# A Runge-Kutta step whose sums are opened in PSUM by VectorE instead of by identity matmuls

### Which function is being tuned?

```python
def _derivative(q, p, drive, coupling, bias):
    i_couple = jnp.tanh(q) @ coupling.T
    dq = q - q ** 3 / 3.0 - p + drive + i_couple + bias
    dp = EPSILON * (q + ALPHA - BETA * p)
    return (dq, dp)

def _rk4_step(q, p, drive, coupling, bias):
    dq1, dp1 = _derivative(q, p, drive, coupling, bias)
    dq2, dp2 = _derivative(q + 0.5 * DT * dq1, p + 0.5 * DT * dp1, drive, coupling, bias)
    dq3, dp3 = _derivative(q + 0.5 * DT * dq2, p + 0.5 * DT * dp2, drive, coupling, bias)
    dq4, dp4 = _derivative(q + DT * dq3, p + DT * dp3, drive, coupling, bias)
    q_next = q + DT / 6.0 * (dq1 + 2 * dq2 + 2 * dq3 + dq4)
    p_next = p + DT / 6.0 * (dp1 + 2 * dp2 + 2 * dp3 + dp4)
    return (jnp.clip(q_next, -CLAMP, CLAMP), jnp.clip(p_next, -CLAMP, CLAMP))
```

### What was edited?

Two of the tiles that TensorE added with a plain identity (y1, y2 and z for the second, third and fourth sum) were the last of a series of mixes, one was the only one. Now VectorE writes the last mix straight into the bank pair, and TensorE adds to what stands there. The eight PSUM tensors become one tensor of eight banks, so that one VectorE instruction can write both banks of a pair. The q2 term of the fourth sum goes from a VectorE mix to a scaled-identity product. VectorE's first mix of the fourth sum now stands ahead of the second mix of the third. Once before the first step, TensorE opens banks 2 and 3 with an identity product.

```diff
-        bank = [ctx.enter_context(nc.psum_tensor(f"bank{i}", [P, 512], F32)) for i in range(8)]
+        banks = ctx.enter_context(nc.psum_tensor("banks", [P, 8, 512], F32))
+        bank = [banks[:, i, :] for i in range(8)]
...
                 couple(t, 0, even)
                 pe.wait_ge(y1_ready.sem, y1_ready.at(t, 1))
-                add_tile(odd, ident[:, :], net["y1"], True)
                 add_tile(odd, q0_ident, q_of[0], False)
                 couple(t, 1, odd)
                 pe.wait_ge(y2_ready.sem, y2_ready.at(t, 2))
-                add_tile(even, ident[:, :], net["y2"], True)
                 add_tile(even, q1_ident, q_of[1], False)
                 couple(t, 2, even)
-                pe.wait_ge(z_ready3.sem, z_ready3.at(t, 4))
-                add_tile(odd, ident[:, :], net["z"], True)
+                pe.wait_ge(z_ready3.sem, z_ready3.at(t, 3))
+                add_tile(odd, q2_ident, q_of[2], False)
                 if t > 0:
                     turn_out(t - 1)
                 couple(t, 3, odd)
 
-            pe.wait_ge(consts3.sem, 3)
+            pe.wait_ge(consts3.sem, 4)
             pe.wait_ge(kept_in.sem, 16)
+            for j in range(C):
+                last = mm(bank[2 + j][:, 0:B], ident[:, :], ident[:, :], start=True, stop=True)
+            last.then_inc(opened.sem, 1)
             open_step(0)
...
+            act.activation(q2_ident, ident[:, :], ACT.Copy, scale=EXTRA[3]["q2"]).then_inc(consts3.sem, 1)
...
+            def pair_of(k):
+
+                return banks[:, k:k + C, 0:B]
...
-                mix(net["y1"], p0, EXTRA[1]["p0"], x_now, y1_ready)
                 mix(net["y2"], p0, EXTRA[2]["p0"], x_now, y2_ready)
+                if t > 0:
+                    dve.wait_ge(q_raw_ready.sem, q_raw_ready.at(t - 1, C))
+                mix(pair_of(2), p0, EXTRA[1]["p0"], x_now, y1_ready)
                 cubed(t, 0)
                 raised(t, 0)
 
                 dve.wait_ge(y2_ready.sem, y2_ready.at(t, 1))
-                mix(net["y2"], q_of[0], EXTRA[2]["q0"], net["y2"], y2_ready)
                 mix(z_sum, p0, EXTRA[3]["p0"], x_now, z_ready3)
+                dve.wait_ge(q_ready.sem, q_ready.at(t, 2 * C))
+                mix(pair_of(0), q_of[0], EXTRA[2]["q0"], net["y2"], y2_ready)
                 cubed(t, 1)
                 dve.wait_ge(z_ready3.sem, z_ready3.at(t, 1))
                 mix(z_sum, q_of[0], EXTRA[3]["q0"], z_sum, z_ready3)
                 raised(t, 1)
 
                 dve.wait_ge(z_ready3.sem, z_ready3.at(t, 2))
-                mix(z_sum, q_of[1], EXTRA[3]["q1"], z_sum, z_ready3)
+                dve.wait_ge(q_ready.sem, q_ready.at(t, 3 * C))
+                mix(pair_of(2), q_of[1], EXTRA[3]["q1"], z_sum, z_ready3)
                 cubed(t, 2)
-                dve.wait_ge(q_ready.sem, q_ready.at(t, 3 * C))
-                dve.wait_ge(z_ready3.sem, z_ready3.at(t, 3))
-                mix(z, q_of[2], EXTRA[3]["q2"], z_sum, z_ready3)
                 raised(t, 2)
...
+            dve.wait_ge(opened.sem, 1)
             for t in range(T):
                 net_step(t, t % 2)
```

More of the change, by code:

```diff
@@ L393, in build @@
         drive_of = (net["drive0"], net["drive1"])
-        q0_ident, q1_ident, minus_ident = view("q0_ident", 7424, P), view("q1_ident", 7552, P), view("minus_ident", 7680, P)
+        q0_ident, q1_ident, minus_ident, q2_ident = (view(n, 7424 + P * k, P) for k, n in enumerate(("q0_ident", "q1_ident", "minus_ident", "q2_ident")))
         assert 1024 + 256 * len(names) <= 7424
@@ L462, in build @@
         p_ready, p_raw_ready, p_scaled_ready, q_scaled_ready = (sem(n, k) for n, k in (("p_ready", 1), ("p_raw_ready", 1), ("p_scaled_ready", 1), ("q_scaled_ready", 3)))
-        y1_ready, y2_ready, z_ready3 = (sem(n, k) for n, k in (("y1_ready", 1), ("y2_ready", 2), ("z_ready3", 4)))
+        y1_ready, y2_ready, z_ready3 = (sem(n, k) for n, k in (("y1_ready", 1), ("y2_ready", 2), ("z_ready3", 3)))
+        opened = sem("opened")
         p_sum_ready = sem("p_sum_ready", 3)
@@ L1777, in net_step @@
             def net_step(t, par):
-                x_now, p0, z, p_sum = drive_of[par], net["p0"], net["z"], net["p_sum"]
+                x_now, p0, p_sum = drive_of[par], net["p0"], net["p_sum"]
                 z_sum = z_bank[:, 0:C * B].rearrange("p (c b) -> p c b", c=C)
```

### What did one profiled run look like?

The page is one execution under the profiler, slowest core; times in us unless marked ns, Lnnn a source line. Parts: engine busy times, 40 slices in busy tenths (PEclk is TensorE's granted clock), DMA queues, the critical chain, the costliest instruction groups (busy, mean ns, idle before and its releaser), DMA issues.

```text
span 1866.4 us, 36855 instructions
## 1 busy us (share of the span) xinstructions
PE 1759.2 (94%) x15111; PEld 1470.0 (79%) x15111; DVE 1188.9 (64%) x2671; ACT 847.3 (45%) x1852; POOL 386.1 (21%) x276
## 2 busy tenths in 40 slices
PE   8999899899999999999999999999999965799998
PEld 7999788678778877877887788778778853699998
DVE  3444344475856756684676677476746656688887
ACT  3355453354345335434543443454344321377776
POOL 0156200040013004000400310040022004133333
PEclk9999999999999999999999999999999986799999
DMA  8068544243243324334332433333233200000000
GB/s 322 0 251 313 225 149 146 78 171 134 70 158 136 136 68 181 114 114 159 115 135 89 161 136 114 120 129 136 91 140 132 91 9 1 1 19 18 21 19 21
DMA packets 43615, 215.71 MB, mean 116 GB/s; under 512 B 4332, under 2 KB 12232, under 8 KB 22472
## 3 DMA queue, kind: packets, MB, share of 16 engines
q1 hardware_dynamic: 43136, 213.40, 31.2%
q10 hardware_dynamic: 328, 0.18, 0.0%
HBM read 188.01 MB, written 25.56 MB: 114 GB/s over the span
## 4 chain that ended last, share of the span: by engine, by line
PE 66%; DVE 13%; issue 9%; POOL 5%; ACT 4%; DMA 2%; SPq 0%; POOLq 0%; ACTq 0%; DVEq 0%
PE bank L848 24%; PE bank L914 14%; PE bank L897 6%; DVE arena L1568 4%; PE bank L787 4%; PE bank L777 4%; POOL arena L724 2%; PE bank L991 2%; PE bank L938 2%; PE bank L888 2%; PE bank L838 2%; PE bank L983 1%; PE bank L1016 1%; PE bank L1007 1%; PE bank L827 1%
## 5 line engine op out<-in xcount | busy, mean ns | idle before, releaser
L848 PE MATMUL bank<-xm_high,w_ring 128*128 128x512 f32 x1024 | 337.9, 401 | 8.6 <-DVE xm_low L1595 4.2
L1222 ACT ACTIVATE arena<-bank,col 128x512 f32<-128x512 f32 x256 | 173.9, 689 | 308.5 <-PE bank L848 308.4
L848 PEld LDWEIGHTS bank<-xm_high,w_ring 128*128 128x128 f32 x1024 | 194.2, 190 | 55.2 <-ACT arena L1222 5.4
L671 POOL TENSOR_TENSOR rstd<-spread,minus_half 128x4 f32<-128x4 f32 x24 | 24.3, 1012 | 949.1 <-DVE spread L1504 749.4
L848 PE MATMUL bank<-xm_low,w_ring 128*128 128x512 f32 x512 | 201.1, 393 | 0.0
L671 POOL TENSOR_TENSOR rstd<-ss,minus_half 128x32 f32<-128x32 f32 x32 | 172.8, 5429 | 111.1 <-DVE ss L1601 111.1
L914 PE MATMUL bank<-split,w_out 128*128 128x512 f32 x768 | 190.0, 398 | 0.2 <-issue 0.2
L1568 DVE STREAM_TRANSPOSE arena<-arena 32x512 f32<-32x512 f32 x256 | 179.9, 703 | 4.9
L914 PEld LDWEIGHTS bank<-split,w_out 128*128 128x128 f32 x768 | 140.1, 188 | 35.9 <-issue 6.8
L848 PE MATMUL bank<-w_ring,xm_high 128*128 128x512 f32 x512 | 161.4, 396 | 0.0
L1222 ACT ACTIVATE arena<-bank 128x512 f32<-128x512 f32 x176 | 103.7, 594 | 123.3 <-PE bank L848 78.1
(11 more groups left out here) (157 smaller groups left out, 3200.2 us busy)
## 6 DMA issues: line engine op xcount, KB each, us to landing
w_ring<-w_parts SPq DMA_DIRECT2D x128, 1024.0 KB, 6.0
w_out<-w_parts SPq DMA_DIRECT2D x32, 1024.0 KB, 4.8
w_parts<-split SPq DMA_DIRECT2D x40, 512.0 KB, 3.5
arena<-in_L_cond_qkv_w SPq DMA_DIRECT2D x12, 512.0 KB, 11.0
arena<-in_x SPq DMA_DIRECT2D x4, 1024.0 KB, 8.6
out_x<-arena SPq DMA_DIRECT2D x32, 128.0 KB, 1.7
arena<-in_L_cond_out_w SPq DMA_DIRECT2D x1, 2048.0 KB, 9.9
arena<-in_L_cond_ffn_w SPq DMA_DIRECT2D x4, 512.0 KB, 7.4
```

The source lines that it names most:

```text
L671: pool.tensor_tensor(dst, src, minus_half[:, 0:n], ALU.pow).then_inc(dst_ready.sem, 1)
L848: last = mm(ps[:, :], narrow(c, n), wide(c, w), start=((c, n, w) == (0, 0, 0)), stop=((c, n, w) == last_pass))
L1222: act.activation(dst, ps[:, 0:width], func, **kw).then_inc(ring.emptied_sem["act"], 1)
```

### How fast was the old version?

| | |
|---|---|
| time, median of 3 runs | 1867.19 us (1866.4 to 1868.18) |
| profiled execution, its own time | 1868.17 us |
| its span | 1866.4 us |
| TensorE, VectorE, ScalarE, GpSimd busy, whole span | 94%, 64%, 45%, 21% |
| 1700 to 1850 us (inside the network stage): TensorE, VectorE, ScalarE, GpSimd busy of 150 us | 146.32, 132.01, 106.27, 55.02 |
| granted TensorE clock there | 1.00 |
| 1600 to 1622 us (just ahead of and into it): TensorE busy of 22 us, granted clock | 14.10, 0.61 |
| weight loads of eight coupling matmuls, at 1616.71 and at 1703.80 us | 1.83 and 0.97 us |

### What was expected?

The bound was taken as a loop of tanh on ScalarE, coupling on TensorE and raise on VectorE. Saving 0.19 us x 32 = 6 us, less about 0.4, gave 5.6 us: 1861.6 us, 8 in 10 between 1857.5 and 1866.8.

### What happened to the run time?

New time over old: 0.9961, so close to no change.

The changed kernel takes 1859.98 us (median of 7, 1857.73 to 1863.44) against 1867.12 us before (median of 7): ratio 0.9961, 95% interval [0.9952, 0.997], that is 7.1 us or 0.4% faster. The profiled execution has a span of 1858.3 us and a time of 1859.99 us.

What follows compares the result with a forecast made beforehand.

Steps and rivals of the forecast that it cites:

- Third sum, the mix with q2 ahead of the raise: Third sum: without that VectorE mix the raise follows the coupling, 1.40 us after the tanh instead of 1.49; 0.09 us saved.
- Fourth sum, TensorE's wait for the mixed tile and its addition: Fourth sum: without the 0.25 us wait the raise comes 1.45 us after the tanh, by VectorE's order, not 1.55; 0.10 saved.
- The dependence on GpSimd's earlier sum: Fourth sum: its saving needs GpSimd's sum released about 0.33 us earlier; otherwise little is gained, about 1866 us.
- First and second sum unchanged: First two sums of each step: no time saved, the second being bound by VectorE's order.
- 0.4 us lost at the start, for the opening matmuls and one more scaled identity: Stage opening, once: extra opening matmuls and the fourth scaled identity cost about 0.4 us.
- The strongest way to slower, a fall of TensorE's clock: Last stage: TensorE about 80% busy drops its clock; steps about 12 us, kernel about 2005 us; slower overall 0.10.
- TensorE's load as the bound: Experiments' rival, each step: 62 matmuls of about 0.11 us in 7.61 us set the time; no chance given.

Runs made afterwards that it cites:

- the kernel with only 50 matmuls a step: Changed kernel with the fourth sum's q2 term put back from TensorE to a VectorE mix before the third raise: 1863.32 us, ratio 0.9985.

### Why was the prediction right, and where its terms were off?

The prediction was 1861.6 us, by 0.19 us saved in each of 32 steps and 0.4 us lost once; the kernel took 1859.98 us (1867.12 before, ratio 0.9961 [0.9952, 0.997]).

**The main cause.** A step of the network ends with the fourth raise, in which VectorE takes the step's last sum out of PSUM into the next q, and that starts when the later of two paths is ready: TensorE's coupling (the matmuls on tanh(q)), which follows the third raise and the fourth tanh, and the p path, GpSimd's sum followed on VectorE by the mix of the next p (the p mix), the cubic and the clip of p. Before the change TensorE's path was ready 6.89 us after the step's first tanh and the p path, 0.88 us from p mix to raise, at 6.80. The change shortens both, and the raise starts at 6.69 us. The end still goes by TensorE: the raise comes 1.07 us after the start of its coupling (1.08 before) and 0.27 us behind the clip, where 0.20 is enough when nothing else holds it, so that the p path would have allowed 6.62. TensorE's path became shorter in two places: the third raise follows its coupling directly (third sum 1.81 to 1.73 us), and the fourth coupling no longer waits for a mixed tile (it starts 0.36 us after the tanh instead of 0.47; fourth sum 2.27 to 2.15). A step falls from 7.61 to 7.42 us, which is 6.1 us over 31 steps and most of the 7.1.

**What the parts are worth.** With nothing but the exchanged order of VectorE's two mixes, which releases GpSimd one slot earlier and starts the p mix 0.23 us earlier, a step stayed at 7.61 us and the kernel at 1866.94 us (ratio 1.0 [0.999, 1.0009]). With everything but that early release of GpSimd a step took 7.50 us and the kernel 1863.35 us. With everything but the move of the q2 term to TensorE it took 7.49 us and 1863.32 us. With the second and third sum still opened by TensorE it took 7.455 us and 1860.88 us. (All beside 1866.39 us for the kernel before.) So the early release is needed for 0.08 to 0.09 us of the 0.20, and is worth nothing without the rest: it shortens the path that is second. No run took away TensorE's wait in the fourth sum alone; that it is worth most of the fourth sum's 0.12 us is read from the rows.

Point by point:

- **Third sum, the mix with q2 ahead of the raise: 0.09 us predicted.** Right. The raise came 1.49 us after the tanh before and 1.40 after the change, now waiting for TensorE; with the mix put back it was 1.48.
- **Fourth sum, TensorE's wait for the mixed tile and its addition: 0.10 us predicted.** Right in size, 1.55 to 1.43 us after the tanh, 0.12 saved, but with the wrong path as the one that is left last, and two small errors that made up for each other. I put the coupling's limit at 1.40 us after the tanh and VectorE's order (p mix, cubic, clip, raise) at 1.45, and so took VectorE for the limit. The slot between clip and raise behind the 1.45 was read where the raise waited for TensorE (0.29 us); where nothing holds the raise it is 0.20, as the kernel with the late release showed, and VectorE's order allows 1.36. The coupling allows 1.43: the fourth raise stood 1.07 or 1.08 us behind the start of its coupling in every kernel where TensorE held it, 0.03 more than in the first and third sum (1.04). Why it is 0.03 more was not pursued.
- **The dependence on GpSimd's earlier sum.** Right in kind, too strong in size. I said that without it only little is gained, about 1866 us; without it the kernel took 1863.35 us and still gained 0.115 us a step. The same 0.09 us between clip and raise was one error. The other: released late, GpSimd's first operation was faster, 0.73 us instead of 0.83, so that the p mix came 0.22 us later and not 0.33.
- **First and second sum unchanged.** Right in the usual step: 1.73 and 1.80 us, before and after. In the second sum TensorE now waits for the tanh instead of working through, and yet the raise starts 1.48 us after the tanh as before, without a wait for TensorE: cubic, one mix and raise follow each other on VectorE. But the additions that left these two sums are not free: with them back a step took 0.04 us longer, where TensorE came to the third coupling 0.39 us after its tanh instead of 0.36.
- **0.4 us lost at the start, for the opening matmuls and one more scaled identity.** The loss is there, but it did not stay, so the net is wrong in sign. The first tanh comes 1.70 us after the stage's start instead of 1.51, and the first coupling 3.49 us after it instead of 3.07, which is 0.42 us lost. But the granted clock of that stretch is 0.61, near the 1.2 GHz level, and the weight loads of eight coupling matmuls took 1.83 us there instead of 0.97; in the second sum of the first step the raise waited 0.70 us for TensorE before and not at all after, and from its tanh to the next it took 2.13 us instead of 2.75, 0.62 less. That the removed matmuls are the cause there is argued from these rows, not isolated. Stage start to the first clip of q fell from 11.57 to 11.29 us, 0.08 us more than a usual step gains. This and two stray longer steps in each trace (7.96 and 7.97 us before, 7.61 and 7.62 after) bring the stage to 6.6 us. The remaining 0.5 us of the medians is of the size of the scatter ahead of the stage, which starts anywhere between 1609.95 and 1615.35 us in six profiles.
- **The strongest way to slower, a fall of TensorE's clock.** It was feared because TensorE would be only about 80% busy, and did not happen. TensorE was busy 141.25 of 150 us (94%) instead of 146.32, with waits of 0.29 to 0.39 us ahead of three of the four couplings, and its granted clock stayed at 1.00, the 2.4 GHz level. The 80% come out as 54 matmuls of 0.11 us in a step of 7.4; the 98% beside them come from the profile, which counts queueing in the engine as busy, so the two were never on one scale. In the kernel with only 50 matmuls a step TensorE was busy 136.70 of 150 us, and the clock was 1.00 too.
- **TensorE's load as the bound.** Before the change TensorE was busy 98% of the stage, and two sums took 1.80 us where 16 matmuls take 1.78: it looked like the bound. The kernel with the second and third sum opened by TensorE again has 62 matmuls a step, as before the change, and TensorE was busy 147.84 of 150 us in it; it took 7.455 us a step, so the load was not the bound. The kernel with 50, four fewer than the change, was slower than the change (7.49 us a step).

The rows behind the point on the start, first coupling and second raise. Before:

```profile
1616.71 1.83 PEld L1132 LDWEIGHTS bank<-arena 128*128 128x128 f32 x8
...
1621.27 0.49 DVE L1769 SCALAR_TENSOR_TENSOR arena<-bank,arena 128x128 f32<-128x128 f32 x2 [0.70 <-PE bank L1132]
```

After:

```profile
1615.67 1.83 PEld L1134 LDWEIGHTS banks<-arena 128*128 128x128 f32 x8
...
1619.60 0.49 DVE L1777 SCALAR_TENSOR_TENSOR arena<-banks,arena 128x128 f32<-128x128 f32 x2
```

Left open: why two steps of each trace are 0.17 to 0.36 us longer than the rest. In all six traces the two lie nine steps apart; the cause was not pursued.

### What carries over to other kernels?

In a loop through several engines, look at the point where the paths join and measure how much sooner the second one is ready than the one that ends last: here it was 0.09 us, so shortening the first path alone gave about that (0.115 us a step), shortening the second alone gave nothing, and both together 0.20. An engine that the profile shows 98% busy need not be the bound: here its work fitted between the signals that it waits for. The gap between two instructions is a slot only where nothing held the second: read it where the row names no wait and the other path is known to be early. And a path made shorter can run into a third: here the cubic came to wait for ScalarE's square, 0.40 us after its start, once the p mix was early.

### What did the runs show of the hardware?

VectorE writing one instruction's result into two banks took about as long as a write into SBUF: 426 ns on average into banks, 421 into SBUF, 128 x 256 f32 with both inputs in SBUF, in the stage after the change. The groups of instructions of the kernel after, in the network stage:

```profile
L1763 DVE SCALAR_TENSOR_TENSOR banks<-arena 128x256 f32<-128x256 f32 x96 | 37.9, 426 | 0.0
L1763 DVE SCALAR_TENSOR_TENSOR arena<-arena 128x256 f32<-128x256 f32 x64 | 26.9, 421 | 10.1 <-POOL arena L726 8.3 <-PE banks L1164 1.6
```

GpSimd's first operation of a step, the same in all kernels, took 834 ns on average after the change:

```profile
L713 POOL TENSOR_TENSOR arena<-x_feat,arena 128x256 f32<-128x256 f32 x32 | 26.7, 834 | 131.2 <-DVE banks L1763 129.1 <-DVE arena L1783 2.1
```

In the kernel before it took 729 ns:

```profile
L711 POOL TENSOR_TENSOR arena<-x_feat,arena 128x256 f32<-128x256 f32 x32 | 23.3, 729 | 140.8 <-DVE bank L1755 138.8 <-DVE arena L1775 2.0
```

Columns of these groups: line, engine, operation, out<-in, shapes, count, busy us, mean ns, idle before and its releasers. Released one slot later in the changed kernel it took 729 ns, and released one slot earlier in the kernel before 833. Early, it starts while VectorE runs the mix of q0 with y2, two inputs in SBUF; late, while VectorE runs the cubic, which has one input in PSUM. The early start after the change, where the first row holds two mixes and the second of them is the one with q0:

```profile
1692.54 0.76 DVE L1763 SCALAR_TENSOR_TENSOR banks<-arena 128x256 f32<-128x256 f32 x2
...
1693.04 0.84 POOL L713 TENSOR_TENSOR arena<-x_feat,arena 128x256 f32<-128x256 f32 x1 [4.15 <-DVE banks L1763]
```

The 0.11 us go off the 0.33 that the early release gives. The Trainium skill, "SBUF — State Buffer", section "SBUF: two separate sides", says that VectorE with two SBUF inputs and GpSimd reading SBUF share a pair of ports, and that the later one waits for the whole of the other's instruction. The traces agree in direction, with 0.11 us; by the rows above the mix had 0.26 us left when GpSimd started, so a wait for the whole remainder they don't show. That the shared ports are the cause was not isolated.
